# Repeated field rows from two DMA queues instead of one, in a fused DLRM tower

### Which function is being tuned?

```python
e = jnp.stack([tbl_0[ids[:, 0]], ..., tbl_31[ids[:, 31]]], axis=1)      # (2048, 32, 16)
xk = e
for W in (W0, W1, W2):                                                  # each (32, hk, 64)
    xk = relu(einsum('bmd,bhd,mhk->bkd', e, xk, W))
    outs.append(sum(xk, axis=2))
h = concatenate([z, dense_ctx], axis=1)                                 # z: the three outs
h = relu(h @ W_top1 + b_top1); h = relu(h @ W_top2 + b_top2)
return h @ W_top3
```

### What was edited?

The repeated rows of the upper partitions are issued by ScalarE on its own DMA queue. The first eight units are issued after ScalarE has evicted the first x1; after that the issue for unit n + 3 stands at the head of ScalarE's step n. The lower partitions' rows and the stores of the fields stay on SyncE.

```diff
+LEAD = 3
@@ block.sync, keep_rows(n)
                 if n >= KEPT:
                     sp.wait_ge(s_prod[2], n - KEPT + 1)
-                for r in range(2):
-                    row = 16 * r + GT * g
-                    sp.dma_start(
-                        kept[64 * r:64 * r + 64, n % KEPT, :, :].rearrange("p a n -> p (a n)"),
-                        x0_rows[s // 2, s % 2:s % 2 + 1, row:row + GT, :].rearrange("j m n -> j (m n)")
-                        .to_broadcast([64, GT * BLK])).then_inc(s_kept[n % KEPT], 16)
+                sp.dma_start(
+                    kept[0:64, n % KEPT, :, :].rearrange("p a n -> p (a n)"),
+                    x0_rows[s // 2, s % 2:s % 2 + 1, GT * g:GT * g + GT, :].rearrange("j m n -> j (m n)")
+                    .to_broadcast([64, GT * BLK])).then_inc(s_kept[n % KEPT], 16)
@@ block.scalar
+            def keep_rows(n):
+
+                s, g = n // 4, n % 4
+                if n % 8 == 0:
+                    act.wait_ge(s_stored, 16 * (n // 8 + 1))
+                if n >= KEPT:
+                    act.wait_ge(s_prod[2], n - KEPT + 1)
+                act.dma_start(
+                    kept[64:128, n % KEPT, :, :].rearrange("p a n -> p (a n)"),
+                    x0_rows[s // 2, s % 2:s % 2 + 1, 16 + GT * g:16 + GT * g + GT, :].rearrange("j m n -> j (m n)")
+                    .to_broadcast([64, GT * BLK])).then_inc(s_kept[n % KEPT], 16)
...
             take_x1(0)
+            for n in range(8):
+                keep_rows(n)
             act.wait_ge(s_wtop, 16 * 6)
 
             for n in range(LAST):
                 p, o = next_pair(n)
                 for i in range(GT):
+                    if i == 0 and 8 <= n + LEAD < UNITS:
+                        keep_rows(n + LEAD)
```

### Where does the old version spend its time?

The page is one execution under the profiler, slowest core; times in us unless marked ns, Lnnn a source line. Parts: engine busy times, 40 slices in busy tenths (PEclk is TensorE's granted clock), DMA queues, the critical chain, the costliest instruction groups (busy, mean ns, idle before and its releaser), DMA issues.

```text
span 1498.0 us, 14456 instructions
## 1 busy us (share of the span) xinstructions
PE 1353.7 (90%) x5496; PEld 458.8 (31%) x5496; DVE 1159.9 (77%) x534; ACT 502.4 (34%) x732; POOL 645.8 (43%) x677
## 2 busy tenths in 40 slices
PE   4043999999999999999999999999999999999997
PEld 3121332323333333333333333333333333333333
DVE  0002798988988989888988888888989888888881
ACT  0021333343333334333434343333333343333221
POOL 6745145444545555344544455453545442111110
PEclk9996999999999999999999999999999999999998
DMA  7027999999999999999999999999999999989820
GB/s 157 7 53 153 203 212 216 215 216 213 213 218 223 209 213 207 209 200 203 213 212 216 216 209 211 203 202 206 213 213 219 219 220 203 203 198 203 195 55 0
DMA packets 71075, 283.49 MB, mean 189 GB/s; under 512 B 26887, under 2 KB 35722, under 8 KB 38110
## 3 DMA queue, kind: packets, MB, share of 16 engines
q1 hardware_dynamic: 53438, 275.46, 85.6%
q0 software_dynamic: 16384, 4.23, 2.6%
q10 hardware_dynamic: 1184, 2.88, 0.5%
HBM read 278.30 MB, written 4.20 MB: 189 GB/s over the span
## 4 chain that ended last, share of the span: by engine, by line
PE 64%; DVE 19%; issue 8%; another core or an unknown queue 5%; ACT 3%; DMA 1%; POOL 0%; SPq 0%; DVEq 0%; ACTq 0%; POOLq 0%
PE accs L460 46%; DVE prod L405 18%; PE acc L449 7%; PE wide L439 4%; PE exch L481 2%; PE exch L475 1%; PE exch L500 1%; PE wide L431 1%; PE exch L476 1%; ACT sq L304 1%; DMA prod<-in_sel_sums 1%; DVE parts L394 1%; PE exch L487 1%; ACT xp L324 0%
## 5 line engine op out<-in xcount | busy, mean ns | idle before, releaser
L405 DVE TENSOR_TENSOR prod<-kept,xp 128x2048 f32<-128x2048 f32 x512 | 1142.3, 2283 | 219.4 <-PE accs L460 118.4
L460 PE MATMUL accs<-prod,w2s 128*64 128x512 f32 x2048 | 978.5, 601 | 32.3 <-DVE prod L405 26.6
L460 PE MATMUL accs<-prod,w1s 128*64 128x512 f32 x2048 | 965.5, 601 | 13.3 <-DVE prod L405 13.3
L217 POOL DMA_INDIRECT emb<-in_tbl,idx x512 | 485.3, 948 | 165.7 <-issue 144.8
L460 PEld LDWEIGHTS accs<-prod,w1s 128*64 128x64 f32 x2048 | 257.3, 137 | 414.7 <-issue 409.7
L460 PEld LDWEIGHTS accs<-prod,w2s 128*64 128x64 f32 x2048 | 250.9, 136 | 225.2 <-issue 135.1
L304 ACT ACTIVATE sq<-wide 128x1024 f32<-128x1024 f32 x160 | 163.4, 1021 | 325.3 <-PE wide L439 232.8
L246 POOL TENSOR_TENSOR x3y<-x3y 64x512 f32<-64x512 f32 x32 | 40.7, 1273 | 476.0 <-ACT x3y L333 476.0
L449 PE MATMUL acc<-sq,u 128*64 128x512 f32 x640 | 196.3, 600 | 0.2 <-ACT sq L304 0.2
L226 POOL TENSOR_TENSOR zin<-zin 128x512 f32<-128x512 f32 x32 | 41.0, 1282 | 188.2 <-ACT zin L327 182.9
L439 PE MATMUL wide<-x,sums 64*128 64x512 f32 x320 | 81.4, 505 | 16.3 <-ACT x L293 11.2
(11 more groups left out here) (38 smaller groups left out, 390.5 us busy)
## 6 DMA issues: line engine op xcount, KB each, us to landing
kept<-x_rows SPq DMA_DIRECT2D x512, 512.0 KB
emb<-in_tbl,idx POOLq DMA_INDIRECT x512
x_rows<-fields SPq DMA_DIRECT2D x32, 128.0 KB
prod<-in_sel_fold ACTq DMA_DIRECT2D x1, 2560.0 KB
w1s<-in_L_rec_W SPq DMA_DIRECT2D x2, 256.0 KB
w2s<-in_L_rec_W SPq DMA_DIRECT2D x2, 256.0 KB
wt<-in_W_top SPq DMA_DIRECT2D x1, 512.0 KB
prod<-in_sel_sums SPq DMA_DIRECT2D x1, 320.0 KB
```

Of the source, the lines that this page charges most:

```text
L217: pool.indirect_dma_start(emb[t % 2][:, m, :], None, tables[m], bass.IndirectOffsetOnAxis(ap=idx[:, t, m:m + 1].bitcast(U32), axis=0)).the ...
L405: nc.vector.tensor_tensor(prod[:, BUFS * (layer - 1) + n % BUFS, :, :], kept[:, q % KEPT, :, :], xp[layer][:, :].unsqueeze(1).to_broadcast ...
L460: return mm(accs[64 * (layer - 1):64 * layer, s % 2, :], wk[layer][:, t, :], prod[:, BUFS * (layer - 1) + n % BUFS, i, :], start=t == 0, s ...
```

### What were the times without the change?

| | before |
|---|---|
| median of 3 runs | 1501.23 us |
| the profiled execution | 1499.85 us |
| its span | 1498.0 us |
| PE busy | 1353.7 us (90%) |
| DVE busy | 1159.9 us (77%) |
| POOL busy | 645.8 us (43%) |
| ACT busy | 502.4 us (34%) |
| queue q1 (SyncE's), share of 16 engines | 85.6% |
| queue q10 (ScalarE's) | 0.5% |
| bytes moved | 283.49 MB, mean 189 GB/s |

### What was expected?

It took row transfers to set the pace from 300 to 500 us and TensorE from 500 to 700 us, with a ceiling that two queues raise. Sum: 1501 - 30 - 5 + 20 = 1486 us, range 1450 to 1520.

### Did it help?

The edit cost 1.2% of the run time.

| | before | after |
|---|---|---|
| median of 10 runs | 1502.55 us | 1520.67 us |
| lowest to highest | 1495.79 to 1506.44 | 1513.15 to 1527.16 |
| span of the profiled execution | 1498.0 us | 1517.1 us |
| PE / DVE / ACT busy | 1353.7 / 1159.9 / 502.4 us | 1364.5 / 1159.6 / 502.4 us |
| q1 / q10, share of 16 engines | 85.6% / 0.5% | 42.7% / 42.3% |

The change made the kernel 1.2% slower: ratio 1.0117, 95% interval 1.0092 to 1.0142. 1486 us with a range of 1450 to 1520 was forecast.

The account below looks back on a forecast made before the run.

Parts of the forecast that it names:

- From 300 to 500 us the loop goes at the pace of the transfers: Loop, 300 to 500 us: 1 MB per unit takes 4.86 us at 216 GB/s, against 4.82 us per unit measured.
- Two queues serve both halves at once and the ceiling rises: Row transfers: 16 engines write one partition half, then the other; two queues would serve both at once, above 207 to 216 GB/s.
- The 400 to 549 GB/s of the first microseconds: Before the loop: transfers over all partitions ran at 400 to 549 GB/s, taken as sign that the written half limits.
- The remote and issue waits, 43.7 us between 300 and 1400 us, are largely waits for rows, and 30 us of them come back: VectorE's idle time outside TensorE's waits: 30.0 us "remote" and 13.7 us "issue" at 300 to 1400 us; gain counted, 30 us.
- The further 5 us: VectorE's waits for TensorE in the loop: a shorter row wait lets them shrink a little, some 5 us gained.
- 16 us for ScalarE's issues ahead of x2's eviction: Second layer's eviction, already late for VectorE in some 27 places: a 0.6 us issue ahead of each costs 16 us.
- 4 us at the start: Before the loop: upper rows wait until ScalarE evicts the first x1 at 122 us, then a half lands; costs 4 us.
- The way named for a slower outcome: Loop: ceiling stays, upper rows issued up to 5 us late, 32 pairs wait about 1 us more; 1553 worst, 1525 likely.

### Why was the prediction wrong?

**What decided it.** The kernel got 18 us slower (1502.55 to 1520.67) because TensorE's completion signals reach VectorE and ScalarE late around GpSimd's bursts of eight embedding gathers, and the changed kernel has more of that where VectorE waits for them. With the gathers taken out of the loop, the kernel before and the changed one take 1256.4 and 1255.0 us from unit 8 to unit 255 (a unit is 1 MB of repeated rows, and there are 256), a difference of -1.4 us; with the gathers they take 1269.2 and 1286.5 us on another chip, a difference of 17.3. With the same gathers issued two per unit, no signal (kernel before) or 6 of 511 (changed) are late, and the two kernels take 1473.68 and 1478.96 us, where on that chip the kernel before takes 1504.31 and the changed one 1518.86: a loss of 14.6 us has become one of 5.3.

**"From 300 to 500 us the loop goes at the pace of the transfers": wrong, and the step on which the rest stood.** It was read from a DMA share of 1.01 and from 1 MB / 216 GB/s = 4.86 us, close to the 4.82 us of a unit. (The share "97 to 102%" is 97 and 101% in the rows that it names.) But a unit's rows are asked for when one of the ten slots of `kept` comes free, so the rate follows the loop, and the queue is seldom empty because requests run ahead. Placed by their packets, the kernel before's rows land on average 8.1 us before their product and never less than 3.8 us before it (from unit 10 on); after the change 6.4 and 3.1 us. With the gathers spread out the old single queue moved 221 GB/s in the same stretch, so 216 was no ceiling either. A share near 1 said that packets were in flight, not that anybody waited for them. VectorE's wait rows named no row transfer between 300 and 1400 us; that was there to be read.

**"Two queues serve both halves at once and the ceiling rises": neither part showed.** Rows pile up at the start. Busy time by stretch there, kernel before and then changed (last column GB/s), then ScalarE's first row issues in the changed kernel:

```profile
105.00:125.00 20.00, 6.53 (x21) 1.45 (x18) 2.80 (x2) 4.55 (x6) 15.12 (x17) 0.74 1.03 214
```
```profile
115.00:125.00 10.00, 0.00 (x0) 0.00 (x0) 0.00 (x0) 1.64 (x3) 7.56 (x9) 0.50 1.05 202
125.00:135.00 10.00, 6.30 (x14) 2.01 (x14) 4.58 (x2) 0.00 (x0) 7.56 (x9) 0.68 1.04 204
```
```profile
116.99 1.14 ACTq L292 DMA_DIRECT2D kept<-x_rows  x2
118.16 4.58 ACTq L292 DMA_DIRECT2D kept<-x_rows  x6
```

The kernel with one row queue moves 214 GB/s, the one with two 202 to 204. But by their packets the two queues did not work side by side here: the upper rows were asked for from 117.0 us on, the first packet of them moved at 121.5 us, and the last of the lower rows' started at 121.8 us; each half came alone, at about 200 GB/s. In the loop, 300 to 1400 us, both queues carried at least a quarter of the bytes in only 11% of the quarter microseconds, and the rate there was 192 GB/s, against 204 over the whole stretch. So the halves were served mostly in turn, and where they overlapped nothing was gained; whether the limit lies on the half that is written was not tested by itself. The 400 to 549 GB/s of the first microseconds belonged to loads of weights and constants. The Trainium skill, "DMA: Bandwidth & Descriptors", section "Issuing engines are not separate DMA queues", says that DMAs started by different engines run on the same 16 DMA engines and interleave, so that a second issuer saves only sequencer time. That no rate was gained agrees with it; at the start the packets came one queue after the other rather than interleaved.

**"The remote and issue waits, 43.7 us between 300 and 1400 us, are largely waits for rows, and 30 us of them come back": wrong.** VectorE's waits that the profile puts down to "remote" or "issue" grew to 61.3 us. They went with TensorE's late signals: with the gathers removed from the loop both kinds are gone, with the row traffic as heavy as ever (219 GB/s in 300 to 500 us). The prediction named the doubt ("part of the remote waits may be something other than transfers") and then counted 30 us all the same. The further 5 us, from shorter waits for TensorE, did not come either: 118.4 us before, 117.4 after.

**"16 us for ScalarE's issues ahead of x2's eviction": too large.** VectorE's waits for x2 (layer 1's output, which ScalarE evicts), over the whole span, went from 10.4 to 12.3 us. The timeline shows ScalarE's queue issuing (0.45 us each) while its engine is computing. With ScalarE's waits of the change alone added, the kernel before took 0.9997 of its time. Yet issues are not harmless: with 64-byte transfers issued at those places and all rows left on SyncE's queue it took 1.0138 times its time, while the "remote" and "issue" waits between 300 and 1400 us rose to 54.0 us and those for x2 stayed (7.7 us, 8.0 before); with both halves of the rows issued there, 1.0045, and the waits for x2 rose to 20.3 us over the whole span.

**"4 us at the start": about right in the profile, by luck.** The first product came at 126.3 us instead of 122.2; by unit 8's first product 2.2 us were left. But ScalarE had evicted the first x1 by 118.1 us, not at 122, and what the first product then waited for was the upper rows' turn behind the lower ones. Without the gathers the same delay is 12.7 us, since nothing then hides it.

**The way named for a slower outcome** (the ceiling stays, and ScalarE issues upper rows so late that each pair waits for them) had the right side and the wrong mechanism: the upper rows were issued 3.0 us later in the mean and still landed in time.

**Left open.** Why issues on ScalarE make the holding set in earlier within a burst was not found. Nor does the trace tell what holds TensorE's signals, or whether it is the matmul's last write or the signal itself that is late. No run kept the gathers and dropped the row traffic, so whether the holding needs both isn't known. Two row queues by themselves are not needed for the loss; whether they add to it in the changed kernel wasn't separated.

### What carries over to other kernels?

A DMA share near 100% did not bound this kernel, whose wait rows named something else: place the landing against the use before paying for more bandwidth. When an engine idles "remote" on a single core, compare the end of the producer's instruction with the time of its semaphore update; if they differ by microseconds, look at what a third engine does at that moment. Try spreading GpSimd's gathers over the loop instead of issuing them in bursts: here that gave 1.9%, about half of it at the start, and more than any placement of the row transfers moved.

### What did the runs show of the hardware?

While GpSimd issues a burst of eight indirect gathers, with the DMA engines busy, TensorE's semaphore updates come up to 3.8 us after the matmul's recorded end in the kernel before and up to 4.4 us in the changed one (5.2 us in its repeat), several at once, typically about 2 us after the burst. At the start, where 32 gathers run in one burst (97.3 to 137.0 us before the change), the signal of unit 0 came 12 us late. Without gathers in the loop none of 1,140 signals was over 0.3 us late, and with two gathers per unit 6 of 1,020. It is TensorE's signals that are seen late: of VectorE's own updates that the traces have between 170 and 1400 us, none of 405 before and of 397 after was over 0.3 us late, and of ScalarE's 2 of 442 and none of 438. With 256 DMA issues on ScalarE's queue VectorE's waits for x2 grew by 2 us over the whole kernel, and with 512 by 10 us. And a timing that looks chaotic can be stable: the same odd pairs lost time in both profiles of the changed kernel.
